# Layer 0 of the next chunk three banks later in a two-layer compressed interaction network on eight cores

**Trace summary.** One profiled execution on the slowest core, in us unless ns is written; L12 is line 12 of the kernel. 1 busy time (PEld: TensorE's weight loads), 2 busy tenths in 40 slices (PEclk: granted clock), 3 DMA queues, 4 the chain that ended last, 5 costly groups with the idle time before them and its releaser, 6 DMA issues. The chain is left out here.

```text
span 244.4 us, 3822 instructions; the slowest of 8 cores (240.1 to 244.4 us)
## 1 busy us (share of the span) xinstructions
PE 232.6 (95%) x1013; PEld 181.2 (74%) x1013; DVE 216.1 (88%) x590; ACT 202.4 (83%) x682; POOL 153.1 (63%) x118
## 2 busy tenths in 40 slices
PE   7698975999999999999999999999999999999996
PEld 6476853888877867778877877786878787788784
DVE  1578968979999899989998999989998999779981
ACT  4277957899979797999979997989799997998751
POOL 4754672742596847883697459682747357697960
PEclk9999999999999999999999999999999999999999
DMA  5347983976869298658947585929863453880000
GB/s 112 73 97 187 234 175 73 208 213 151 209 150 199 48 229 188 138 108 193 217 107 151 104 248 119 191 54 217 196 149 75 86 86 68 182 238 0 0 3 0
DMA packets 19559, 33.45 MB, mean 137 GB/s; under 512 B 2385, under 2 KB 9042, under 8 KB 19538
## 3 DMA queue, kind: packets, MB, share of 16 engines
q0 software_dynamic: 7856, 15.21, 35.6%
q1 hardware_dynamic: 11538, 17.41, 23.7%
q10 hardware_dynamic: 144, 0.59, 1.0%
HBM read 17.61 MB, written 0.92 MB: 76 GB/s over the span
## 5 line engine op out<-in xcount | busy, mean ns | idle before, releaser
L688 DVE SCALAR_TENSOR_TENSOR acc_dve<-ring,ecol,acc_dve 128x128 f32<-128x128 f32 x392 | 107.4, 340 | 5.4 <-ACT acc_pool L523 4.0
L894 PE MATMUL ring<-f1l,c0h 128*128 128x512 f32 x256 | 103.0, 402 | 3.7 <-DVE f1l L771 2.4
L896 PE MATMUL ring<-f1h,c0l 128*128 128x512 f32 x256 | 100.9, 394 | 0.0
L895 PE MATMUL ring<-f1h,c0h 128*128 128x512 f32 x256 | 100.9, 394 | 0.0
L523 ACT ACTIVATE scaled_t<-ring,ecol 128x128 f32<-128x128 f32 x318 | 91.1, 414 | 7.6 <-PE ring L896 7.2
L894 PEld LDWEIGHTS ring<-f1l,c0h 128*128 128x128 f32 x256 | 48.1, 188 | 20.0 <-DVE f1l L771 4.2
L896 PEld LDWEIGHTS ring<-f1h,c0l 128*128 128x128 f32 x256 | 48.1, 188 | 11.1
L895 PEld LDWEIGHTS ring<-f1h,c0h 128*128 128x128 f32 x256 | 48.2, 188 | 10.2
L385 POOL DMA_DIRECT2D acc_pool<-scaled_t x30 | 31.1, 1048 | 35.1 <-ACT scaled_t L523 34.2
L353 POOL DMA_INDIRECT emb<-in_table,table_row x32 | 34.1, 1064 | 9.0 <-issue 8.1
L523 ACT ACTIVATE acc_pool<-ring,ecol 128x128 f32<-128x128 f32 x112 | 36.2, 394 | 0.0
(11 more groups left out here) (121 smaller groups left out, 228.5 us busy)
## 6 DMA issues: line engine op xcount, KB each, us to landing
acc_pool<-scaled_t POOLq DMA_DIRECT2D x18, 512.0 KB, 5.8
eshift<-scratch SPq DMA_DIRECT2D x28, 256.0 KB, 5.5
e<-scratch SPq DMA_DIRECT2D x21, 256.0 KB, 5.0
acc_pool<-scaled_t POOLq DMA_DIRECT2D x12, 256.0 KB, 9.6
w_raw<-in_w SPq DMA_DIRECT2D x8, 256.0 KB, 5.6
acc_pool<-w_raw POOLq DMA_DIRECT2D x3, 512.0 KB, 5.3
scratch<-emb SPq DMA_DIRECT2D x14, 64.0 KB
w_raw<-in_wt SPq DMA_DIRECT2D x1, 768.0 KB, 6.1
```

Of the source, the lines that this page charges most:

```text
L688: nc.vector.scalar_tensor_tensor(out=acc, in0=t, scalar=e, in1=acc, op0=ALU.mult, op1=ALU.add).then_inc(mac_done, 1)
L894: pe.matmul(o, ch, f1l[:, h:h + HPB], start=True, stop=False)
L895: pe.matmul(o, ch, f1h[:, h:h + HPB], start=False, stop=False)
L896: pe.matmul(o, cl, f1h[:, h:h + HPB], start=False, stop=True).then_inc(filled, 1)
```

**Old kernel.**

- time, median of 3: 247.3 us (246.74 to 247.91)
- the profiled execution's own time: 246.19 us
- its span, slowest core (all cores): 244.4 us (240.1 to 244.4)
- granted clock of the cores: 0.993 to 1.0
- TensorE busy: 232.6 us, 95%
- VectorE busy: 216.1 us, 88%
- ScalarE busy: 202.4 us, 83%
- GpSimd busy: 153.1 us, 63%

**Computes.**

```python
def _cin_forward(inputs, filters):          # inputs: (1024, 32 fields, 32 d)
    x0 = prev = inputs
    outs = []
    for W in filters:                       # (1, 32*32, 128), then (1, 32*128, 128)
        z = jnp.einsum('bhd,bmd->bhmd', x0, prev)
        b, h, m, d = z.shape
        cur = jax.nn.relu(jnp.einsum('bpd,pn->bnd', z.reshape(b, h * m, d), W[0]))
        prev = cur
        outs.append(cur)
    return jnp.sum(jnp.concatenate(outs, axis=1), axis=-1)

e = jnp.stack([tbl_0[ids[:, 0]], ..., tbl_31[ids[:, 31]]], axis=1)
z = _cin_forward(e, (filter_0, filter_1))
h = jnp.concatenate([z, dense_ctx], axis=1)
h = jnp.maximum(h @ W_top1 + b_top1, 0.0)
h = jnp.maximum(h @ W_top2 + b_top2, 0.0)
y = h @ W_top3
```

**Modification.** In chunks 1 to 6 the pieces of layer 0 come about three banks later; FIRST_LATE drops from 4 to 1, so chunk 0 stays nearly as it was. The halving moves from bank 15 to 17. The transpose of the next chunk's embeddings and its copy move from banks 30 and 31 to 10 and 11 in chunks 1 to 6, and the waits around acc0 are changed to match. The sum over d of c0 for chunk c is made at bank 1 of chunk c instead of bank 29 of chunk c - 1.

```diff
-PE_TILE, PE_16, PE_Z1, PE_ECOL = (14, 16, 18, 20), 22, 28, 30
-ACT_HI, ACT_16, ACT_ECOL, ACT_C0, ACT_KEEP, ACT_Z1 = (5, 7, 8, 11), 12, 31, 23, 27, 21
-DVE_PROD, DVE_P16, DVE_LO, DVE_LO16 = (3, 5, 6, 8), 9, (10, 12, 13, 15), 16
-DVE_HALVE, DVE_C0, DVE_Z0, DVE_Z1 = 15, 24, 29, 22
-FIRST_LATE = 4
+PE_TILE, PE_16, PE_Z1, PE_ECOL = (17, 19, 21, 23), 25, 28, (30, 10)
+ACT_HI, ACT_16, ACT_ECOL, ACT_C0, ACT_KEEP, ACT_Z1 = (9, 10, 11, 13), 15, (31, 11), 26, 30, 21
+DVE_PROD, DVE_P16, DVE_LO, DVE_LO16 = (7, 8, 9, 11), 13, (12, 14, 15, 16), 18
+DVE_HALVE, DVE_C0, DVE_Z0, DVE_Z1 = 17, 27, 1, 22
+FIRST_LATE = 1
...
-                        if i == ACT_ECOL:
+                        if i == ACT_ECOL[c > 0]:
                             keep_ecol(c + 1)
...
-                        if i == DVE_Z0 and c > 0:
-                            sum_z0(c + 1)
-                        if i == 0 and c == 1:
-                            sum_z0(1)
                         for n, at in F1_AT.items():
                             if c == 0 and i == at + 2 and n not in F1_POOL:
                                 low_f1(n)
                         if c == 0 and i == BANKS1 // 4 + 2:
                             sum_z0(0)
+                    if i == DVE_Z0 and c > 0:
+                        sum_z0(c)
...
                 if c:
-                    pe.wait_ge(c0_ready, c + 2 if c > 1 else 2)
+                    pe.wait_ge(c0_ready, max(c + 1, 2))
                 pe.transpose((acc0 if c > 1 else misc)[:, 0:P], emb[:, c], ident).then_inc(ecol_turned, 1)
...
                 if item == 0 and r >= 2:
                     pe.wait_ge(c0_ready, r)
-                    pe.wait_ge(ecol_ready, r - 1)
+                    pe.wait_ge(ecol_ready, r if r > 2 else 1)
...
-                    if c < LAST and i == PE_ECOL:
+                    if c < LAST and i == PE_ECOL[c > 0]:
                         turn_ecol(c + 1)
```

**Outcome.** Slower: a run takes 0.85% more time than it did.

The kernel became slower: 248.81 us (median) against 246.53 us for the kernel before, measured anew beside it, ratio 1.0085 (95% interval 1.0064 to 1.0106), about 2.1 us. The forecast was 245.6 us, faster.

The account below looks back on a forecast made before the run. TensorE, nearly full, was taken as the bound, held up by VectorE's lag: of 2.9 us above its floor in chunks 2 to 6, 1.7 us would be won, 247.3 - 1.7 = 245.6 us, range 243.6 to 248.2 us.

Parts of the forecast that it names:

- TensorE's floor: Chunks 2 to 6: at 0.23 us a matmul, no chunk below about 26.0 us; they lie 2.9 us above in sum.
- The products leave GpSimd's adds behind: VectorE, chunks 2 to 6: with the products at bank 7, after GpSimd's adds, the excess of about 5.3 us goes.
- The 16-shift lo is held longer: VectorE: one sub now ahead of the halving holds the 16-shift lo about 0.6 us longer, six times: 3.6 us back.
- VectorE's net gain: VectorE: 5.3 us of product excess gone, less 3.6 us for the longer held 16-shift lo, nets 1.7 us.
- The sum over d fits into VectorE's wait at a chunk's start: VectorE, chunk start: the sum falls into its 0.71 us wait for ScalarE, removing up to 0.6 us of lag a chunk.
- Slack at bank 26 and at the next bank 0: Both banks come with about 0.0 to 0.2 us of slack, so stalls of about 0.2 us a chunk stay.
- its way to a slower kernel: Next chunks' bank 0: lag meets c0l, made 3 banks nearer its matmul; six 0.4 us waits, 249.5 us; slower 0.17.

**Why the prediction was wrong.**

The forecast was 245.6 us, 1.7 us faster; the change made the kernel 2.1 us slower.

**The main cause.** The change holds two costs that the forecast left out, of like size. The first is the place of the halving, VectorE's add of the two halves of the previous chunk's sums, which moved from bank 15 to 17. With the halving alone put back the kernel took 1.0009 times the time before, against 1.0085 with the change whole: 1.9 us. Its lateness reaches TensorE on two ways. ScalarE's relu of c1, which needs what GpSimd makes from those halves, stayed at bank 21, so ScalarE waits for GpSimd over 3 us a chunk (22.0 us in all, 3.4 us before the change) and brings its lag to the next chunk's first banks. And the GpSimd add that the halving releases holds VectorE's 16-shift lo, two banks ahead of bank 20; VectorE empties bank 20 late, and TensorE idles ahead of bank 26 for 0.45 us a chunk (mean of eight cores). With the relu of c1 and what follows it three banks later ScalarE's waits fell to 8.2 us, but this idle time was still 0.34 us. With the 16-shift lo ahead of the halving it was gone, but the wait for c1 grew and a chunk took 26.8 us instead of 26.4. With the halving back it was 0.02 us and a chunk took 25.9 us. That the place of the halving costs the 1.9 us is thus shown; how they divide between the two ways is open.

The second cost is at the end: the loads of the top layers' weights start when the last c0 is kept, which moved from bank 27 to 30, so they are issued 2.5 us instead of 4.8 us ahead of the last DMA add. The halving that needs this add waits 1.8 us and starts 7.6 us after the add's issue, and ScalarE waits 3.0 us for it. With these loads held until the last halving the kernel took 1.0029 times the time before: 1.4 us less than with the change whole. In the kernel before, the same loads moved closer to the add, and nothing else, made it 1.023 times as long. With both costs taken out of the changed kernel it took 0.9932 times: 1.7 us faster than before.

**TensorE's floor: right.** The forecast set 26.0 us for a chunk and 2.9 us in sum above it in chunks 2 to 6. With both costs out, a chunk took 25.8 to 26.0 us on the slowest core, with TensorE idle for about 0.1 us of it.

**The products leave GpSimd's adds behind: right in kind, too large in size.** The forecast was that the whole excess of 5.3 us in chunks 2 to 6 goes. The second and third product are free now (1.28 us for the two), but the first still meets GpSimd: it took 1.38, 1.36, 1.33, 1.90 and 0.68 us, an excess of 3.2 us over 0.68 each, since GpSimd's last add ends as late as 84.7 us where the product starts at 83.9 us. So 2.1 us went on the slowest core, not 5.3. The Trainium skill, SBUF — State Buffer, section "Who interferes with whom", says that a VectorE instruction with two SBUF inputs contends with a GpSimd instruction that reads SBUF, and that the second one waits for the first. The traces agree: the product ended at 85.2 us, about half a microsecond behind GpSimd's add, and VectorE's emptying of PSUM banks, with one big SBUF input and one from PSUM, took the same 1.11 to 1.12 us for four instructions beside GpSimd's adds as elsewhere.

**The 16-shift lo is held longer: right in sign, too large in size, and not followed to TensorE.** Held by GpSimd's add of acc_dve, it took 2.02 to 2.05 us instead of 1.75, so 0.3 us more and not 0.6: 1.7 us over six chunks where 3.6 us were forecast. What the forecast called VectorE's net gain of 1.7 us was thus 2.1 less 1.7, some 0.4 us. Moving the lo ahead of the halving took its hold away (0.68 us), and the kernel took 1.0236 times the time before, because the halving came later still.

**The sum over d fits into VectorE's wait at a chunk's start: wrong as the kernel ran.** The forecast counted up to 0.6 us a chunk. After the change the sum waited 0.44 us for ScalarE's copy of c0, and the first bank behind it another 0.45 us. With the halving put back the sum waited only once, 0.4 us in all, and the first bank behind it still about 0.45 us a chunk. The place is free only while ScalarE isn't late.

**Slack at bank 26 and at the next bank 0: the right place, too small a stall.** The forecast gave bank 26 a slack of 0.0 to 0.2 us and a stall of about 0.2 us a chunk. TensorE idled there 0.45 us a chunk in the mean of the cores; on the slowest core its weight load waited up to 0.97 us. At bank 0 no wait for c0l shows in the chunks that the forecast spoke of, so its way to a slower kernel, c0l too close to the matmul that needs it, did not happen. (Six waits of 0.4 us would have made that way 249.7 us, not 249.5.)

**The step that failed.** It is the one from VectorE's net gain to 1.7 us won on TensorE. The forecast followed TensorE and VectorE and took all other moves as shifts without a price. For the halving it counted only the longer hold of the 16-shift lo. It did not ask what reads the result of the moved halving (GpSimd, then ScalarE at a bank that did not move), nor what the moved copy of c0 releases besides the next chunk (1.3 MB of loads). The runs showed 1.9 us for the first and 1.4 us for the second in place of nothing. Both are waits that the kernel before hardly shows, 3.4 us over seven chunks and none.

**What to carry to other kernels.**

When a piece of a hand-placed schedule moves, list who waits for its semaphore, on every engine and on the DMA queue, and compare their places, not only those of the engine that is full: a consumer left in place can turn two banks of lateness into a ring through three engines. And see which transfers the moved semaphore starts, and what is in flight then. When a run takes one chain of waits away and the stall stays, look for a second chain of like length behind it: here only the constant from which both start, the halving's bank, brought the chunks back. If a change loses though its own mechanism shows in the trace, look for the constant next to it: here one constant put back and one wait added turned 2.1 us lost into 1.7 us won.

**What the runs showed of the hardware.**

An accumulating DMA of GpSimd, of the same size in each run, landed the later the closer behind plain loads it was issued (the time to the halving that waits for it, on all cores):

| kernel | loads ahead of the add | add to halving |
|---|---|---|
| before | 4.8 to 5.5 us | 5.7 to 6.3 us, halving did not wait |
| with the change, c1's relu and what follows three banks later | 3.5 to 3.6 us | 5.3 to 7.4 us, halving waited on six of eight cores |
| with the change | 2.5 to 2.6 us | 6.5 to 8.7 us |
| with the change, 16-shift lo ahead of the halving | 2.5 to 2.6 us | 6.6 to 8.8 us |
| with the change, halving put back | 1.5 to 2.0 us | 7.7 to 9.9 us |
| before, loads later | 0.6 to 1.3 us | 8.4 to 10.5 us |
| with the change, loads after the halving | 7.1 us behind it | 5.6 to 5.8 us, halving did not wait |
| the same, halving put back | 7.4 to 8.2 us behind it | 6.1 to 6.9 us, halving did not wait |

Where the trace records the landing itself (four cores of each kernel), it came 4.4 us after the issue with the loads after the halving, 5.2 to 5.5 us before the change, 6.5 to 8.6 us with the change and 8.3 to 9.5 us with the loads later in the kernel before.

The Trainium skill, DMA: Bandwidth & Descriptors, section "Queues, rings and completion order", says that each DMA engine takes turns between the queues it has work for, a packet at a time. This agrees with an add that takes 4.4 us without these loads and up to 9.5 us close behind loads of another queue; no run here shows the packets' order itself.
